# Attention scores from a two-part float32r split, two heads side by side in row tiles of 64

## The chip, the cores and the metric

The kernel runs on one core of a Trainium2 chip. TensorE (PE) multiplies, its weight loads (PEld) are listed apart, VectorE (DVE), ScalarE (ACT) and GpSimd (POOL) do the elementwise work, and SyncE's queue (SP) issues every DMA. The metric is the device time of one execution in microseconds.

## The reference

```
x  = hidden [16, 512, 128];  xn = layernorm(x)
q, k = xn @ Wq, xn @ Wk      # 16 heads of 16 features
v    = xn @ Wv               # 16 heads of 8
feature_map(z) = [1, z / 2, z x z / (4 sqrt 2)]    # so fm(q).fm(k) is a square of q.k
qk  = tril(fm(q) @ fm(k).T);  num = qk @ v;  den = fm(q) . cumsum(fm(k))
att = (num / den) @ Wo
ffn = 8 experts of 64 (top 2 of a sigmoid router, weight = mean over tokens) + a shared one of 128
out = x + att + ffn
```

The kernel takes fm(q).fm(k) as ((q.k)/4 + 1)^2 / 2 plus 1/2; it needs q.k itself with nearly full float32 precision, since the square comes after it.

## The kernel before, in words

There are 16 batches of 512 tokens. One loop body (`iteration`, rolled for batches 2 to 14) does three batches at once: the attention of batch i, the experts and the output of batch i-1, and the projections of Q and K for batch i+1.

**Projections.** Four tiles (Q and K for eight heads each, order Q0, K0, Q1, K1) are written by `project_tile`, three float32r products of 512 columns each. Each tile is split in three bf16 parts: ACT writes part 0 (`part0`, L410), DVE the rest (L555), its bf16 copy (L567) and the last part (L560). SP copies pieces of the parts into `q_stack` and `k_stack` (L216): 96 rows a head are six slots of 16 rows, `Q_SLOTS` and `K_SLOTS` say which part goes into which slot, so that one bf16 product over 96 rows sums the six products of parts that matter. An octet of heads has a stack of its own, filled by 12 DMAs; octet o of the next batch needs only tiles 2o and 2o+1.

**Attention.** Heads go in groups of four, each in five units of 1024 columns in a pair of PSUM banks; two such pairs alternate, so unit u waits for the square of unit u-2. Units 0 to 3 of a group are key blocks 3, 1 and 0 of one head (128, 384 and 512 columns), unit 4 is key block 2 of all four heads (4 x 256). ACT squares each unit into `wts` (L387), POOL zeroes what lies above the diagonal (L298, L300, L303), and `weighted` (L850) multiplies with the values, one group behind, the four heads in four column tiles of 32. ACT copies its sums out as `raw_sums` (L394).

**Order on the engines.** It is written out by hand in slots: slot u issues unit u and then what the tables `GATE_SLOTS`, `UP_SLOTS`, `PROJECT_SLOTS`, `DOWN_SLOTS` and `OUT_SLOT` assign to it; three small PSUM banks rotate through the products of experts, values, projections and output. On SP the queue of one body is, in order: stacks of octet 1 of batch i (12 DMAs), `xres`, four DMAs of the sums of batch i-1 to DRAM, `den`, `num`, `recip`, `rec`, two DMAs of the experts' choices, stacks of octet 0 of batch i+1 (12 DMAs), `out`. The sums wait for the last `raw_sums` of batch i-1, which ACT writes after unit 5 of batch i; the first unit of batch i+1 waits for all 12 DMAs of octet 0.

Of the kernel before, what the change touches and what calls it, by code (L numbers as in the profile page):

```python
# [14 lines left out]
NB, S, D = 16, 512, 128  # L15
# [13 lines left out]
PARTS = 3  # L29
Q_SLOTS = (0, 1, 2, 0, 1, 0)  # L30
K_SLOTS = (0, 0, 0, 1, 1, 2)
KROWS = F * len(Q_SLOTS)
VW = 32
LN_EPS, TOP_EPS, ATT_EPS = 1e-5, 1e-8, 1e-9
MASKS = 2 * GROUP + 1
# [13 lines left out]
V_SLOT, PROJECT_SLOTS = 2, (10, 10, 11, 11)  # L49
SEL_SLOT = 0  # L50
GATE_SLOTS, UP_SLOTS = (0, 1, 5, 6, 7), (1, 2, 5, 6, 7)
DOWN_SLOTS = (12, 15, 15, 16)
OUT_SLOT = 17
# [8 lines left out]
def moe_attention_program(nc, x, w_in, w_v, w_o, w_down, w_route, route_bias, out):  # L62
# [3 lines left out]
    with ctx:  # L66
# [6 lines left out]
        def scratch(name, shape, dt=fp32):  # L73
# [10 lines left out]
        q_st = sb("q_stack", [KROWS, NOCT, OCT, S], bf16)  # L84
        k_st = sb("k_stack", [KROWS, NOCT, OCT, S], bf16)
        qk_parts = sb("qk_parts", [P, 2 * NOCT, PARTS, S], bf16)
        rest = sb("rest", [P, 2, S])
# [70 lines left out]
        qk_ps, part0_ready, rest_ready, part1_ready, part2_ready = (sem(n) for n in (  # L158
            "qk_ps", "part0_ready", "rest_ready", "part1_ready", "part2_ready"))
# [5 lines left out]
        STACK_DMAS = 2 * len(Q_SLOTS)  # L165
# [23 lines left out]
        def _(sp):  # L189
# [13 lines left out]
            def stacks(b, o):  # L203


                if not isinstance(b, int) or b > 0:
                    sp.wait_ge(scores_ready, (b - 1) * SLOTS + 2 * UNITS * (o + 1))
                    sp.sem_inc(turns, 1)
                for n, (stack, slots) in enumerate(((q_st, Q_SLOTS), (k_st, K_SLOTS))):
                    tile = 2 * o + n  # L210
                    for part, ready in enumerate((part0_ready, part1_ready, part2_ready)):
                        sp.wait_ge(ready, b * 4 + tile + 1)
                        sp.sem_inc(turns, 1)
                        for r in range(len(slots)):
                            if slots[r] == part:
                                sp.dma_start(stack[r * F:(r + 1) * F, o], qk_parts[:, tile, part]).then_inc(stack_in[o], 16)  # L216
# [60 lines left out]
        def _(pool):  # L277
# [12 lines left out]
            def mask(b, u):  # L290
# [5 lines left out]
                if j < GROUP:  # L296
                    v = w.rearrange("p (a n) -> p a n", a=2)[:, :, 0:P]
                    nc.gpsimd.affine_select(out=v, in_=v, pattern=[[0, 2], [1, P]], **keep).then_inc(masked, 1)  # L298
                    v = w[:, 1024 - P:1024]
                    nc.gpsimd.affine_select(out=v, in_=v, pattern=[[1, P]], **keep).then_inc(masked, 1)  # L300
                else:
                    v = w.rearrange("p (a n) -> p a n", a=GROUP)[:, :, 0:P]
                    nc.gpsimd.affine_select(out=v, in_=v, pattern=[[0, GROUP], [1, P]], **keep).then_inc(masked, 1)  # L303
# [50 lines left out]
        def _(act):  # L354
# [51 lines left out]
            def part0(b, t):  # L406
                act.wait_ge(qk_ps, b * 4 + t + 1)
                if not (isinstance(b, int) and b == 0):
                    act.wait_ge(stack_in[t // 2], b * (16 * STACK_DMAS))
                nc.scalar.activation(qk_parts[:, t, 0, :], tile_bank(b, t), ACT.Copy).then_inc(part0_ready, 1)  # L410

            def part1(b, t):
                act.wait_ge(rest_ready, b * 4 + t + 1)
                nc.scalar.activation(qk_parts[:, t, 1, :], rest[:, t % 2, :], ACT.Copy).then_inc(part1_ready, 1)
# [9 lines left out]

            def iteration(i, attend, experts, project):
                f, n = i - 1, i + 1
                first, second, final = (isinstance(i, int) and i == k for k in (0, 1, NB))
# [3 lines left out]
                for u in range(SLOTS):  # L431
                    if attend:
                        square(i, u)
                    if first:
                        for q, slot in enumerate(LOGIT_SLOT):
                            if u == slot:
                                quad_out(q)
                            if u == slot + 1:
                                logits_out(q)
                        if u in PAIR_SLOT:  # L440
                            transposed(PAIR_SLOT.index(u))
                        if u in SIGMOID_SLOT:
                            sigmoids(SIGMOID_SLOT.index(u))
                        if u == FIRST_V_SLOT:
                            v_out(i)
                        if u == ROOT_SLOT:
                            root(2)
                    if u == UNITS - 1 and attend and experts:
                        v_out(i)
                    if u % UNITS == 0 and attend:  # L450
                        if u < 2 * UNITS:
                            if experts:
                                sums_out_of_psum(f, NG - 2 + u // UNITS)
                        else:
                            if first and u == 2 * UNITS:
                                act.wait_ge(w_split, 1)
                            sums_out_of_psum(i, u // UNITS - 2)
                    if experts and u in GATE_SLOTS:
                        silu(f, GATE_SLOTS.index(u))
                    if second and u == SEL_SLOT:  # L460
                        act.wait_ge(selT_ps, 1)
                        nc.scalar.activation(selT[:].rearrange("p q n -> p (q n)"), ps_x[0][:],
# [613 lines left out]
```

## Time and profile before

| | us |
|---|---|
| median of 3 runs | 675.8 (673.91 to 684.6) |
| profiled execution | 668.26 |
| its span | 666.5 |
| busy: PE / PEld | 597.1 / 384.3 |
| busy: ACT / DVE / POOL | 445.1 / 374.9 / 268.0 |
| bytes moved by DMA | 87.31 MB, 131 GB/s on average |

Busy time is what an engine spends in instructions. A busy PE is not PE at its peak, since products are pipelined; the distance between two starts tells more than a duration. The granted clock is a share of 2.4 GHz, and the DMA share is the mean over 16 engines of the time that packets take, which can pass 1 when packets overlap.

### The profile page before, as it was taken

What the parts mean: (1) busy time and instruction counts of PE and PEld (TensorE: products, weight loads), DVE (VectorE), ACT (ScalarE), POOL (GpSimd) and SP (SyncE); (2) the same over time, 40 slices, a digit from 0 to 9 for tenths busy, and PEclk for the clock granted to TensorE, in tenths of its full rate; (3) what the DMA queues carried; (4) which work ended last, traced back from release to release, by engine and by line L of the source; (5) the groups of instructions that cost most, each with busy time, mean ns of one, the idle gap of its engine ahead of it and who ended that gap; (6) DMA issues with size and microseconds to landing.
All of it is one profiled execution on the core that took longest, in us unless ns stands there. A gap on an engine that the chain in (4) does not pass through costs nothing.

```text
span 666.5 us, 15113 instructions
## 1 busy us (share of the span) xinstructions
PE 597.1 (90%) x4808; PEld 384.3 (58%) x4808; DVE 374.9 (56%) x712; ACT 445.1 (67%) x582; POOL 268.0 (40%) x626
## 2 busy tenths in 40 slices
PE   2187876999999999999999999999999999899996
PEld 1154344656666665756656665656566666557565
DVE  6979867546463727355464637274554646273324
ACT  1267865676767677776767677686867776676841
POOL 5346423444443434344443444344443434343420
PEclk9687999999999999999999999999999999999999
DMA  6796495787979696969798796969689897959532
GB/s 213 105 194 80 60 132 108 115 116 172 115 161 137 132 139 137 145 119 166 104 164 122 147 131 144 139 128 158 94 178 117 159 130 127 160 103 167 98 66 59
DMA packets 95683, 87.31 MB, mean 131 GB/s; under 512 B 13808, under 2 KB 88816, under 8 KB 95088
## 3 DMA queue, kind: packets, MB, share of 16 engines
q1 hardware_dynamic: 95664, 87.08, 79.9%
q8 instruction: 10, 0.16, 0.1%
q14 instruction: 9, 0.07, 0.1%
HBM read 27.14 MB, written 9.57 MB: 55 GB/s over the span
## 4 chain that ended last, share of the span: by engine, by line
PE 57%; DMA 15%; SPq 10%; DVE 7%; issue 5%; ACT 5%; ACTq 0%; DVEq 0%
PE ps_av L850 16%; PE ps_s L825 14%; PE ps_x L864 7%; SPq L216 7%; PE ps_x L806 5%; PE ps_x L807 5%; PE ps_x L808 5%; DMA k_stack<-qk_parts 5%; DMA sums<-raw_sums 3%; DMA xnT<-in_x 3%; ACT qk_parts L410 2%; PE ps_x L883 2%; PE ps_x L871 2%; DVE stat L508 1%; ACT raw_sums L394 1%
## 5 line engine op out<-in xcount | busy, mean ns | idle before, releaser
L387 ACT ACTIVATE wts<-ps_s 128x1024 f32<-128x1024 f32 x320 | 322.1, 1028 | 144.7 <-PE ps_s L825 144.7
L298 POOL TENSOR_SCALAR_AFFINE_SELECT wts<-wts 128x256 f32<-128x256 f32 x256 | 115.5, 451 | 341.3 <-ACT wts L387 341.3
L825 PE MATMUL ps_s<-q_stack,k_stack 96*128 96x128 bf16 (+3 forms) x1024 | 185.0, 303 | 23.2 <-DMA k_stack<-qk_parts 19.5
L850 PE MATMUL ps_av<-wts,v_padded 128*32 128x512 f32 (+3 forms) x2048 | 152.2, 438 | 0.8 <-ACT raw_sums L394 0.8
L825 PEld LDWEIGHTS ps_s<-q_stack,k_stack 96*128 96x128 bf16 x1024 | 74.3, 98 | 100.3 <-ACT wts L387 42.5
L575 DVE TENSOR_TENSOR hid<-ps_x,sil 128x512 f32<-128x512 f32 x80 | 55.3, 691 | 113.0 <-ACT sil L404 72.2
L850 PEld LDWEIGHTS ps_av<-wts,v_padded 128*32 128x32 f32 x2048 | 57.6, 110 | 78.5 <-issue 76.0
L300 POOL TENSOR_SCALAR_AFFINE_SELECT wts<-wts 128x128 f32<-128x128 f32 x256 | 94.0, 367 | 0.0
L806 PE MATMUL ps_x<-xa_hi,w_hi 128*128 128x512 f32 x176 | 85.1, 483 | 5.4 <-DVE hid L575 4.8
L864 PE MATMUL ps_x<-wd,hid 128*128 128x128 f32 x640 | 80.4, 277 | 9.0 <-DVE rest L555 7.5
L864 PEld LDWEIGHTS ps_x<-wd,hid 128*128 128x128 f32 x640 | 77.5, 192 | 18.4 <-issue 13.4
L807 PE MATMUL ps_x<-xa_hi,w_lo 128*128 128x512 f32 x176 | 69.7, 396 | 0.0
L808 PE MATMUL ps_x<-xa_lo,w_hi 128*128 128x512 f32 x176 | 69.6, 395 | 0.0
L404 ACT ACTIVATE sil<-ps_x 128x512 f32<-128x512 f32 x80 | 48.8, 610 | 12.3 <-PE ps_x L808 10.7
L555 DVE TENSOR_TENSOR rest<-ps_x,qk_parts 128x512 f32<-128x512 f32 x60 | 41.1, 685 | 19.7 <-ACT qk_parts L410 19.7
L303 POOL TENSOR_SCALAR_AFFINE_SELECT wts<-wts 128x512 f32<-128x512 f32 x64 | 46.0, 719 | 12.8 <-ACT wts L387 11.3
L689 DVE TENSOR_TENSOR_SCAN cum<-ones,ps_x 128x512 f32<-128x512 f32 x16 | 19.5, 1220 | 49.2 <-PE ps_x L808 49.2
L582 DVE TENSOR_TENSOR hid<-hid,chosen 128x512 f32<-128x512 f32 x64 | 43.6, 681 | 5.7 <-DMA chosen<-choices 5.7
L560 DVE TENSOR_TENSOR qk_parts<-rest,qk_parts 128x512 bf16<-128x512 f32 x64 | 44.8, 701 | 2.3
L742 DVE TENSOR_TENSOR y<-ps_x,xres 128x512 f32<-128x512 f32 x16 | 11.1, 691 | 57.9 <-PE ps_x L871 57.9
L806 PEld LDWEIGHTS ps_x<-xa_hi,w_hi 128*128 128x128 f32 x176 | 33.3, 189 | 16.5 <-DVE hid L575 5.8
L394 ACT ACTIVATE raw_sums<-ps_av 128x512 f32<-128x512 f32 x64 | 38.1, 595 | 3.4 <-PE ps_av L850 3.4
(129 smaller groups left out, 562.6 us busy)
## 6 DMA issues: line engine op xcount, KB each, us to landing
q_stack<-qk_parts SPq DMA_DIRECT2D x192, 128.0 KB, 4.4
k_stack<-qk_parts SPq DMA_DIRECT2D x192, 128.0 KB, 6.0
chosen<-choices SPq DMA_DIRECT2D x32, 256.0 KB, 4.3
sums<-raw_sums SPq DMA_DIRECT2D x64, 72.0 KB
xres<-in_x SPq DMA_DIRECT2D x16, 256.0 KB, 7.7
num<-sums SPq DMA_DIRECT2D x16, 256.0 KB, 3.3
rec<-recip SPq DMA_DIRECT2D x16, 256.0 KB, 3.3
out<-y SPq DMA_DIRECT2D x16, 256.0 KB, 2.4
```

What stands on the lines that cost most here:

```text
L216: sp.dma_start(stack[r * F:(r + 1) * F, o], qk_parts[:, tile, part]).then_inc(stack_in[o], 16)
L298: nc.gpsimd.affine_select(out=v, in_=v, pattern=[[0, 2], [1, P]], **keep).then_inc(masked, 1)
L300: nc.gpsimd.affine_select(out=v, in_=v, pattern=[[1, P]], **keep).then_inc(masked, 1)
L387: nc.scalar.activation(wts[:, g % 2, j, :], ps_s[:, u % 2, :], ACT.Square, bias=1.0, scale=0.25).then_inc(squares_ready, 1)
L404: nc.scalar.activation(sil[:, j % 2, :], B_G[j][:], ACT.Silu).then_inc(silu_ready, 1)
L575: nc.vector.tensor_tensor(hid[:, j, :], B_U[j][:], sil[:, j % 2, :], ALU.mult).then_inc(hid_ready, 1)
L806: nc.tensor.matmul(bank, w_hi[:, col:col + P], hi[:], start=True, stop=False)
L807: nc.tensor.matmul(bank, w_lo[:, col:col + P], hi[:], start=False, stop=False)
L808: return nc.tensor.matmul(bank, w_hi[:, col:col + P], lo[:], start=False, stop=True)
L825: return nc.tensor.matmul(dst, k_st[:, o, h, key * P:(key + 1) * P], q_st[:, o, h, key * P:S], start=True, stop=True)
L850: last = nc.tensor.matmul(ps_av[32 * j:32 * j + VW, key * P:S], vp[:, key, g * GROUP + j, :], w, start=(n == 0), stop=(n == 3))
L864: nc.tensor.matmul(B_OUT[:, tok], hid[:, j, tok], wd_s[:, j, :], start=(c == 0 and j == 0), stop=False, skip_group_check=True)
```

## The change

Q and K are split in two float32r parts instead of three bf16 parts: `qk_hi` on ACT, `qk_lo` on DVE. A head then takes three slots, 48 rows. Heads go in pairs: one lies in rows 0 to 47, its partner in rows 64 to 111, and `pair` issues one product for each, into different PSUM banks. A tile now holds eight heads of one side of the pairs, so both stacks need all four tiles; a stack is filled by 12 DMAs of the same 128 KB, each from 64 partitions of a part into 16 rows of a stack, four blocks of 2 KB in a row. The units have the same 1024 columns: 2 x 512 (key block 0 of a pair), 2 x 384 + 2 x 128, and 4 x 256. On PE and ACT the slots give way to sections (units 0 and 1, units 2 and 3, unit 4), with other work between the sections. POOL masks the units by their new layout, with 7 instructions a group instead of 9.

```diff
-PARTS = 3
-Q_SLOTS = (0, 1, 2, 0, 1, 0)
-K_SLOTS = (0, 0, 0, 1, 1, 2)
+PARTS = 2
+Q_SLOTS = (0, 1, 0)
+K_SLOTS = (0, 0, 1)
+ROW_TILE = 64
+SECTIONS = ((0, 1), (2, 3), (4,))
-        q_st = sb("q_stack", [KROWS, NOCT, OCT, S], bf16)
+        q_st = sb("q_stack", [P, HEAD_PAIRS, S], fp32r)
...
-                for n, (stack, slots) in enumerate(((q_st, Q_SLOTS), (k_st, K_SLOTS))):
-                    tile = 2 * o + n
-                    for part, ready in enumerate((part0_ready, part1_ready, part2_ready)):
+                for tile in range(2 * NOCT):
+                    a, n = divmod(tile, 2)
+                    stack, slots = ((q_st, Q_SLOTS), (k_st, K_SLOTS))[n]
+                    for part, ready in enumerate((qk_hi_ready, qk_lo_ready)):
                         sp.wait_ge(ready, b * 4 + tile + 1)
...
-                                sp.dma_start(stack[r * F:(r + 1) * F, o], qk_parts[:, tile, part]).then_inc(stack_in[o], 16)
+                                row = a * ROW_TILE + r * F
+                                sp.dma_start(stack[row:row + F, half].bitcast(fp32),
+                                             qk_parts[o * I:(o + 1) * I, tile, part].bitcast(fp32)).then_inc(stack_in[o], 16)
...
+            def qk_lo(b, t):
+                dve.wait_ge(qk_hi_ready, b * 4 + t + 1)
+                nc.vector.tensor_tensor(qk_parts[:, t, 1, :], tile_bank(b, t), qk_parts[:, t, 0, :].bitcast(fp32),
+                                        ALU.subtract).then_inc(qk_lo_ready, 1)
...
+                def pair(k, key, lo):
+                    for a in range(2):
+                        rows = slice(a * ROW_TILE, a * ROW_TILE + KROWS)
+                        last = nc.tensor.matmul(ps_s[:, u % 2, a * S + lo:a * S + lo + S - key * P],
+                                                k_st[rows, 2 * g + k, key * P:(key + 1) * P],
+                                                q_st[rows, 2 * g + k, key * P:S], start=True, stop=True)
+                    return last
+                if j == GROUP:
+                    pair(0, 2, 0)
+                    last = pair(1, 2, 2 * P)
+                elif j % 2 == 0:
+                    last = pair(j // 2, 0, 0)
                 else:
-                    for jj in range(GROUP):
-                        last = chunk(g * GROUP + jj, 2, ps[:, jj * 256:(jj + 1) * 256])
+                    pair(j // 2, 1, 0)
+                    last = pair(j // 2, 3, 3 * P)
...
+                    elif g == 2 and part == 0:
+                        if project:
+                            projection(0)
+                            projection(1)
+                            projection(2)
```

On PE, in the rolled body, the third group of a batch (units 10 to 13) with the projections began in the kernel before like this; `ps_s` is the scores, `ps_x` the projections:

```order
L825 MATMUL ps_s<-q_stack,k_stack 128x128
L825 MATMUL ps_s<-q_stack,k_stack 128x384
L825 MATMUL ps_s<-q_stack,k_stack 128x512
L919 REGISTER_ALU
L806 MATMUL ps_x<-xb_hi,w_hi 128x512
L807 MATMUL ps_x<-xb_hi,w_lo 128x512
L808 MATMUL ps_x<-xb_lo,w_hi 128x512
L934 REGISTER_ALU
L806 MATMUL ps_x<-xb_hi,w_hi 128x512
L807 MATMUL ps_x<-xb_hi,w_lo 128x512
L808 MATMUL ps_x<-xb_lo,w_hi 128x512
```

and a section of the changed kernel reads like this (the end of a `weighted`, two units, and the first products beside them):

```order
L857 MATMUL ps_av<-wts,v_padded 32x256 x4
L829 MATMUL ps_s<-q_stack,k_stack 128x512 x2
L829 MATMUL ps_s<-q_stack,k_stack 128x384 x2
L829 MATMUL ps_s<-q_stack,k_stack 128x128 x2
L809 MATMUL ps_x<-xa_hi,w_hi 128x512
L810 MATMUL ps_x<-xa_hi,w_lo 128x512
L811 MATMUL ps_x<-xa_lo,w_hi 128x512
```

One unit stood between products before; two units stand between them now, six products in row tiles of 64, between products that use 128 rows.

On ACT the second place is where the sums of a batch leave PSUM for the last time, early in the next batch. Before (from the values' copy on; L387 is a square, L394 the copy of the sums, L404 a silu):

```order
L422 ACTIVATE v_padded<-ps_x2 128x64x8
L384 REGISTER_ALU
L387 ACTIVATE wts<-ps_s 128x1024
L391 REGISTER_ALU
L394 ACTIVATE raw_sums<-ps_av 128x512
L397 REGISTER_ALU
L404 ACTIVATE sil<-ps_x1 128x512
```

and now (L389 is the square, L396 the copy of the sums, L406 a silu):

```order
L421 ACTIVATE v_padded<-ps_x 128x64x8
L386 REGISTER_ALU
L389 ACTIVATE wts<-ps_s 128x1024
L386 REGISTER_ALU
L389 ACTIVATE wts<-ps_s 128x1024
L393 REGISTER_ALU
L396 ACTIVATE raw_sums<-ps_av 128x512
L399 REGISTER_ALU
L406 ACTIVATE sil<-ps_x 128x512
```

One more square stands ahead of the copy of the sums.

## Rows read from the trace of the kernel before

**Rows 1.** The page: busy time by engine, and the chain by engine.
```profile
PE 597.1 (90%) x4808; PEld 384.3 (58%) x4808; DVE 374.9 (56%) x712; ACT 445.1 (67%) x582; POOL 268.0 (40%) x626
PE 57%; DMA 15%; SPq 10%; DVE 7%; issue 5%; ACT 5%; ACTq 0%; DVEq 0%
```
**Rows 2.** Waits in total: who waited for whom, us, times, longest.
```profile
PE ps_s L825 <- DMA k_stack<-qk_parts: 19.5, 6, 14.7
PEld ps_x L806 <- DVE rest L555: 11.3, 13, 0.9
```
**Rows 3.** Timeline, start us, us, engine: first units of two successive batches.
```profile
312.58 0.17 PEld L825 LDWEIGHTS ps_s<-q_stack,k_stack 96*128 96x128 bf16 x3 [1.33 <-DMA k_stack<-qk_parts]
...
349.98 0.17 PEld L825 LDWEIGHTS ps_s<-q_stack,k_stack 96*128 96x128 bf16 x3 [1.24 <-DMA k_stack<-qk_parts]
```
**Rows 4.** Timeline between them: from the last weighted sums to the stacks' DMAs.
```profile
321.79 0.60 ACT L422 ACTIVATE v_padded<-ps_x 128x512 f32<-128x512 f32 x1 [0.88 <-PE ps_av L850]
...
322.28 1.02 ACT L387 ACTIVATE wts<-ps_s 128x1024 f32<-128x1024 f32 x1
...
323.19 0.60 ACT L394 ACTIVATE raw_sums<-ps_av 128x512 f32<-128x512 f32 x1
...
323.81 2.57 SPq L241 DMA_DIRECT2D sums<-raw_sums  x4
...
329.59 0.35 SPq L244 DMA_DIRECT2D den<-sums  x1
...
334.44 1.50 SPq L222 DMA_DIRECT2D chosen<-choices  x2
...
336.30 3.88 SPq L216 DMA_DIRECT2D q_stack<-qk_parts  x6
...
340.39 3.84 SPq L216 DMA_DIRECT2D k_stack<-qk_parts  x6
```
**Rows 5.** Timeline of PE in the same batches: what each kind of work takes.
```profile
313.74 0.39 PE L806 MATMUL ps_x<-xa_hi,w_hi 128*128 128x512 f32 x1
...
314.44 0.61 PE L825 MATMUL ps_s<-q_stack,k_stack 96*128 96x128 bf16 x3
...
316.73 1.06 PE L883 MATMUL ps_x<-wv,xv 128*128 128x128 f32 x8
...
318.32 1.05 PE L825 MATMUL ps_s<-q_stack,k_stack 96*128 96x128 bf16 x7
...
319.30 2.36 PE L850 MATMUL ps_av<-wts,v_padded 128*32 128x512 f32 x32
...
321.59 0.17 PEld L825 LDWEIGHTS ps_s<-q_stack,k_stack 96*128 96x128 bf16 x3 [0.41 <-issue]
...
340.57 2.42 PEld L864 LDWEIGHTS ps_x<-wd,hid 128*128 128x128 f32 x20
```
**Rows 6.** Windows of core 0: us, busy (x instructions) of PE, PEld, DVE, ACT, POOL; PEclk, DMA share, GB/s.
```profile
18.00:20.00 2.00, 1.46 (x5) 0.82 (x3) 1.90 (x8) 0.04 (x1) 1.02 (x2) 1.00 0.77 168
26.00:28.00 2.00, 0.00 (x0) 0.00 (x0) 2.00 (x11) 0.00 (x0) 0.00 (x0) 0.50 1.13 103
...
306.00:308.00 2.00, 2.00 (x19) 1.90 (x18) 0.00 (x0) 1.31 (x2) 0.65 (x2) 1.00 1.16 135
```
**Rows 7.** Groups by form: busy us, mean ns, idle before.
```profile
L825 PEld LDWEIGHTS ps_s<-q_stack,k_stack 96*128 96x128 bf16 x1024 | 74.3, 98 | 100.3 <-ACT wts L387 42.5 <-issue 39.6 <-DMA k_stack<-qk_parts 7.3
...
L560 DVE TENSOR_TENSOR qk_parts<-rest,qk_parts 128x512 bf16<-128x512 f32 x64 | 44.8, 701 | 2.3
...
L807 PEld LDWEIGHTS ps_x<-xa_hi,w_lo 128*128 128x128 f32 x176 | 33.5, 190 | 5.6
...
L567 DVE CAST qk_parts<-rest 128x512 bf16<-128x512 f32 x60 | 26.9, 449 | 2.1
```
**Rows 8.** Timeline of PE in the first batch.
```profile
34.19 1.01 PE L825 MATMUL ps_s<-q_stack,k_stack 96*128 96x128 bf16 x3 [14.73 <-DMA k_stack<-qk_parts]
...
54.54 1.11 PE L783 MATMUL ps_x<-ident,num 128*128 128x128 f32 x4 [3.13 <-DVE rest L555]
```

More of the change, by code:

```diff
@@ L430, in iteration @@
                     sums_out_of_psum(f, NG - 1)
[L431 to L453, printed above, removed]
-                        else:
[L455 to L462, printed above, removed]
-                                             ACT.Copy).then_inc(selT_ready, 1)
-                    if project:
-                        for t, slot in enumerate(FIRST_PROJECT_SLOTS if first else PROJECT_SLOTS):
-                            if u == slot:
-                                part0(n, t)
@@ new lines, in iteration @@
+                for g in range(NG):
+                    for section in SECTIONS:
+                        for j in section:
+                            if attend:
+                                square(i, g * UNITS + j)
+                        if first:
+                            for j in section:
+                                beside_first(g * UNITS + j)
+                            if g > 1 and section[0] == 0:
+                                if g == 2:
+                                    act.wait_ge(w_split, 1)
+                                sums_out_of_psum(i, g - 2)
+                        else:
+                            beside(i, attend, experts, project, g, SECTIONS.index(section))
@@ L471, in _ @@
             for t in range(4):
-                part0(0, t)
-                if t > 0:
-                    part1(0, t - 1)
-            part1(0, 3)
+                qk_hi(0, t)
             root(1)
@@ new lines, in iteration @@
+                for g in range(NG):
+                    for section in SECTIONS:
+                        for j in section:
+                            if attend:
+                                scores(i, g * UNITS + j)
+                        if section[-1] == GROUP:
+                            if g == 0 and experts and not final:
+                                weighted(f, NG - 1)
+                            elif g > 0 and attend:
+                                weighted(i, g - 1)
+                        if first:
+                            for j in section:
+                                beside_first(g * UNITS + j)
+                        elif section[-1] != GROUP:
+                            beside(g, SECTIONS.index(section))
```

271 lines of the change are left out of this document (142 added, 129 removed).

## The prediction

> **What bounds the kernel now.** I read the page first, then the waits, then the timeline of one batch, then the DMA share by windows. The page says PE 90% busy, ACT 67%, DVE 56%, and a chain that is PE for 57% and DMA with its issues for 25% [rows 1]. The waits show that PE also waits, in the rolled body at one place above all: the first unit of a batch waits for the stacks [rows 2, 3]. So two loops close on one batch at nearly the same length, 37.40 us from 312.58 to 349.98.
>
> The loop of PE, from [rows 5]: three float32r products of 512 columns take 0.70 (313.74 to 314.44), and a batch has 15 such triples, 10.5. The experts' down products take 2.42 for ten, so 4.8 for 20. Values take 1.06, the attention output about the same. A `weighted` takes 2.29 (319.30 to 321.59), four make 9.2. Two units of scores take 0.98 (318.32 to 319.30), of which their 2048 columns at the granted 2.4 GHz are 0.85; I put 0.45 for a unit alone, 20 make 9.0. The sum is 35.6; with the 1.3 of the stacks' wait and two short waits for DVE it makes 37.4.
>
> The loop through the DMA queue, from [rows 3, 4]: the first unit at 312.58; the last weighted sums of the batch before are copied out after one square, done at 323.79 (+11.2); the sums to DRAM and back, the reciprocal and the choices take until 336.30 (+12.5); SP issues 12 DMAs until 344.23 (+7.9); the last lands at 349.98 (+5.75). Nothing of this is PE's speed except inside the first 11.2. It is the loop that decides, by 1.3 us.
>
> **The change, part by part.** *Scores on PE.* Columns a batch stay 20,480, but if the two row tiles run side by side they cost half: 4.3 us instead of 8.5 at the granted clock. Against that stand 64 weight loads, 98 ns each in bf16 and 190 ns in float32 forms [rows 7]. What a float32 load costs in a stream is bounded by the down products: 20 loads, each with a product of 128 columns, in 2.42, so 0.12 each [rows 5]. If the loads of a pair go one after the other, each of 32 pairs costs at least 0.24, 7.7 a batch; if they overlap too, 4.3; if the row tiles do not run side by side, the 9.0 of today. The nearest row is the stream of down loads: I take 7.7, a saving of 1.3, bounds 0 and 4.7.
>
> *Changes of the tile form.* Today PE changes it 8 times a batch, into and out of `weighted`. What that costs: the two units ahead take 0.98 for 0.85 of columns, so 0.13; `weighted` takes 2.29 for 5,120 columns, 2.13, so 0.16 [rows 5]. Now each section is entered and left, and `weighted` lies between two forms: six changes a group, 24 a batch, 16 more. At 0.14 each that is 2.2. After a change to full float32 loads the first load of 0.19 [rows 7] may lie open as well: 0.33 each, 5.3. I take 0.2, 3.2. A change might also cost nothing that the gap to the next wait did not hold: low end 0.
> The Trainium skill (TensorEngine Tiling (Array Packing), Key Properties) says that changing the tiling mode drains TensorE; the two gaps above, 0.13 and 0.16, agree. It is the rule that speaks against this change, and the units in twos lessen it.
>
> PE's sum becomes 35.6 - 1.3 + 3.2 = 37.5, bounds 30.9 and 40.9. The halved columns are mostly given back.
>
> *ACT.* It loses nothing in the rolled body: `qk_hi` replaces `part0`, 20 squares of 1.02 stay. But with units in twos the copy of the last sums stands behind two squares instead of one [rows 4]. The squares are what waits behind `v_padded`, which itself waits for `weighted` to end, so the second square of 1.02 is fully open. In the third group, one raw copy and three `qk_hi` follow two squares, and projection 3 waits for `qk_lo` of tile 0: two squares, four copies of 0.6 and a DVE instruction of 0.7 end about 4.6 after the group's start, while PE is there at about 3.6. That replaces the two waits for L555 that PE has now (0.9 and shorter, [rows 2]), so I set it at 0.
>
> *DVE.* Two instructions a tile go, 0.70 and 0.45 [rows 7], 4.6 us a batch. DVE is not the bound; the cover is everything. What is left of the split (one subtraction a tile) is now ahead of `cum` and `att`, and the fourth waits for projection 3. `att` moves back behind projection 3, but its one reader, the attention output, is issued only in the last section of the fourth group, some 5 us later: cost 0.
>
> *POOL.* 7 masks instead of 9 a group, same elements, 40% busy: 0.
>
> *SP and the DMAs.* Still 12 DMAs of 128 KB a stack, 24 a batch. The stacks of the next batch now wait for all four tiles, but the queue comes to them only after the choices, about 24.8 after the first unit; the third group starts about 18 after it and its tile 3 is split some 8.4 later (four squares, five copies and the subtraction), so 26.4, and its pieces are the last of 12 issued over 7.9: cost 0. The packets are 2 KB instead of 1 KB. The DMAs fill the engines from the first stack on: share 1.16 at 135 GB/s [rows 6]. 12 DMAs are 1.573 MB, and from the first issue to the last landing they take 13.68 (115 GB/s). No row has stacks in packets of 2 KB. Two rows bound the rate: while only Q's first pieces moved, into rows 0, 48 and 80, it was 168 GB/s at a share of 0.77; while K's moved, into rows 0, 16, 32 and 48, it was 103 at 1.13. So where the rows lie counts. At 168 it is 9.4 plus about 2 to land, 2.3 less than now; at 103 it is 15.3, 1.6 more. The new order (rows 0, 32, 16, then 0, 16, 32) is more like K's, the larger packets speak the other way: I take no change, 0.
>
> *Sum.* The DMA loop: 37.4 + 1.0 = 38.4, against PE's 37.5 plus its waits. The two loops are then about equal; the DMA loop decides where the waits stay under 0.9. From the first unit of batch 1 to that of batch 15 there are 14 such steps: +14.4. *Ahead of the loop*, PE waits 14.7 for the first stack and 3.1 for a split on DVE [rows 8]; the shorter split gives back part of both: one bf16 copy and one part for each of the tiles in the way, 1.15 each, two or three of them: -3, bounds 0 and -7. Together +11. On the profiled execution of 668.3 that is 680; on the median of 675.8 it is 687, on which scale all times below stand (the median lies 7.5 above the profiled execution).
>
> **The rivals.**
> *Faster: the stacks land sooner.* If packets of 2 KB carry more, the DMA phase is 2.3 shorter, and if pairs and changes of form are cheap PE's sum is about 33 plus 1 of waits. The loop is then 37.4 + 1.0 - 2.3 = 36.1 or a little under: 14 x -1.3 - 3 = -21, 655; with both at their ends 640. For it: the DMA engines are full where stacks move, 1.16 and 1.13 [rows 6]. Against it: the copy of the sums is later. It decides once the phase is over 1.7 shorter. Chance 0.24.
> *Slower: the changes of form make PE the bound.* At 0.33 each and one microsecond of waits, PE's loop is 35.6 - 1.3 + 5.3 + 1 = 40.6; halfway to it, 39.5: +26, 702; at the end 718. For it: gaps of 0.13 and 0.16 were seen with small or fast loads only. Decides from 0.19 a change, with that microsecond of waits. Chance 0.17.
> *Slower: the row tiles do not run side by side,* so the change does not do what it says. Scores stay at 9.0 while 3.2 are added, with 1 of waits 39.8: +31, 707. No row shows row tiles; `weighted` shows four column tiles, but no gain can be read from it. Chance 0.07.
> *Slower: the pieces crowd.* Tiles 0 and 1 go to rows 0 to 47 only, tiles 2 and 3 to rows 64 to 111. At 103 GB/s the phase is 1.6 longer: +2.6 a batch, +33, 709. For it: K's row of 103. Against it: 135 in the steady stretch with both kinds mixed. Chance 0.14.
> By the Trainium skill (SBUF — State Buffer, Door 1: The DMA port swizzle), 16 rows reach 4 of 16 ports, and an estimate from its 436 GB/s gives 109 GB/s for a DMA by itself. The 103 of K's row agrees.
>
> **How the numbers follow.** The forecast (the DMA loop, one square longer) has 0.38 and 687, its own range 675 to 698. Faster 0.24, form changes 0.17, no concurrency 0.07, crowding 0.14. Leaving out the last 0.08 of the fast case and about 0.1 of the slow ones, the range is 650 to 711. 2% is about what this measurement can tell from no change: 662.3 to 689.3. Faster takes 0.22 of the fast case; the forecast gives about 0.26 to no change and 0.12 to slower; the ends of the other cases add 0.06 to no change; slower is 0.46.
>
> **What would show it.** Right: the first unit of a batch still waits for the stacks, by a microsecond or less; two squares between `v_padded` and the copy of the sums; some 38.4 from batch to batch; starts within a pair of score products far closer than 0.2, and loads at about 0.24 a pair. Wrong: no wait for the stacks and a batch under 36.5 (then the DMA phase shrank: look for the rate with stacks alone, and for the last landing); gaps of 0.3 at each section on PE; second products of a pair that start 0.2 after the first. It would also be wrong if the first batches shrink by much more than 7.

## The result: 706.4 us, 4.7% slower

The changed kernel took 706.39 us (median of 4 runs, 705.03 to 713.22) against 676.62 for the kernel before in the same session. The ratio is 1.0474 with a 95% interval of 1.0384 to 1.0564. The profiled run took 705.03, its span is 703.1, where the kernel before had a span of 666.5. Executions fall in a fast or a slow state; the ratios compare fast ones, and the trace of `raw_first` is of a slow one. The two traces lie 36.6 apart and the medians 29.8: the trace of the kernel before is of an execution 8.4 under its median, that of the changed one of an execution 1.4 under. The tables below belong to these two executions.

The page of the changed kernel: busy time by engine, and the chain by engine (the rows that answer to [rows 1]).
```profile
PE 602.7 (86%) x4808; PEld 397.3 (57%) x4808; DVE 308.8 (44%) x588; ACT 439.2 (62%) x578; POOL 220.1 (31%) x498
PE 35%; DMA 25%; SPq 21%; issue 9%; DVE 5%; ACT 4%; ACTq 0%; DVEq 0%
```
DVE and POOL have clearly less to do, as the diff says. PE's share of the span fell from 90% to 86%, and in the chain PE went from 57% to 35% while DMA and its issues went from 25% to 46%. So the time was not lost in PE's products. What PE waits for says where (who waits for whom, us in total, times, longest), first over the whole span, then from the first unit of batch 2 to that of batch 15:
```profile
PE ps_s L829 <- DMA k_stack<-qk_parts: 49.3, 14, 14.5
PE ps_s L829 <- DMA k_stack<-qk_parts: 32.9, 12, 4.5
PE ps_x L809 <- DVE qk_parts L574: 7.9, 13, 0.6
```
The same stretch of the kernel before:
```profile
PE ps_x L864 <- DVE rest L555: 5.8, 13, 0.5
PE ps_x L806 <- DVE rest L555: 5.7, 13, 0.4
PE ps_s L825 <- DMA k_stack<-qk_parts: 4.5, 4, 2.1
```
From batch 2 to batch 14 the kernel before waited for the stacks in 4 of 13 batches, the changed one in 12, and seven times as long in total.

The starts of a batch's first unit, read from the timeline, give the length of each step. Between batch 2 and batch 15 lie 13 steps:

| | before | after | difference |
|---|---|---|---|
| first unit of batch 2 | 128.82 | 137.99 | +9.2 |
| 13 steps | 480.5 (36.96 each) | 506.4 (38.95 each) | +25.9 (1.99 each) |
| from there to the end of the span | 57.2 | 58.7 | +1.5 |

And a step falls into three parts, means of 13:

| | before | after |
|---|---|---|
| first unit to first DMA of the sums | 11.22 | 12.84 |
| that DMA to the first stack DMA | 12.40 | 12.42 |
| first stack DMA to the next first unit | 13.32 | 13.71 |

The second part did not move. The third is not the same thing in both rows: it ends with the DMAs only where PE waits for them, and the kernel before mostly did not wait. Taken from the first stack DMA to the landing of the last, which the traces hold too, the DMA phase is 12.71 before and 13.66 after, +0.95 on the mean of 13. The first part shows two things. ACT's timeline of a batch at the full clock (start us, us, line), where [rows 4] had one square between `v_padded` and the copy of the sums:
```profile
379.64 0.60 ACT L421 ACTIVATE v_padded<-ps_x 128x512 f32<-128x512 f32 x1 [1.35 <-PE ps_av L857]
380.13 1.94 ACT L389 ACTIVATE wts<-ps_s 128x1024 f32<-128x1024 f32 x2
381.94 0.61 ACT L396 ACTIVATE raw_sums<-ps_av 128x512 f32<-128x512 f32 x1
```
Two squares now (x2), the first part is 11.96 in such a batch: +0.74. But in 6 of the 13 batches it is 13.5 to 14.8. These are two successive first units, and the windows behind them (us, busy of PE, PEld, DVE, ACT, POOL; then the granted clock, DMA share, GB/s):
```profile
370.62 0.74 PE L829 MATMUL ps_s<-q_stack,k_stack 48*128 48x512 f32 x6 [1.59 <-DMA k_stack<-qk_parts]
...
407.59 0.74 PE L829 MATMUL ps_s<-q_stack,k_stack 48*128 48x512 f32 x6 [1.58 <-DMA k_stack<-qk_parts]
```
```profile
371.62:374.62 3.00, 3.00 (x17) 2.13 (x16) 1.60 (x2) 3.00 (x5) 1.18 (x3) 1.00 1.08 180
408.59:411.59 3.00, 3.00 (x9) 2.22 (x7) 1.22 (x1) 2.65 (x4) 1.18 (x3) 0.51 1.07 188
```
PE is busy in both windows, but behind the second wait the granted clock is 0.51, the lower of its two levels (1.2 instead of 2.4 GHz), and PE issues 9 instructions in the time of 17. The batch then needs 13.5 until its sums leave. From batch 2 to batch 15 the kernel before had a clock of 1.00 throughout (the first of these two windows; the second is the same stretch of the changed kernel, 0.97):
```profile
128.82:609.32 480.50, 464.22 (x3813) 300.12 (x3810) 253.86 (x414) 345.06 (x442) 199.78 (x469) 1.00 0.86 138
137.99:644.39 506.40, 463.66 (x3814) 307.70 (x3810) 199.32 (x310) 341.83 (x442) 158.68 (x364) 0.97 0.77 131
```
Of the 1.62 that the first part grew, 0.74 is the square and 0.88 the clock.

Ahead of the body, where 9.2 were lost, the wait for a split on DVE, 3.1 in [rows 8], is 5.4, and between 60 and 131 us the granted clock was 1.00 before and 0.85 after:
```profile
PE ps_x L786 <- DVE qk_parts L574: 5.4, 1, 5.4
```
```profile
60.00:131.00 71.00, 58.11 (x484) 34.51 (x476) 51.83 (x111) 46.63 (x65) 25.77 (x60) 1.00 0.72 104
60.00:131.00 71.00, 55.46 (x408) 32.03 (x401) 41.36 (x91) 41.73 (x60) 19.04 (x43) 0.85 0.60 100
```

### The profile page after: what moved, and what is told of

It reads as the page before. It is cut to its first block, busy times and chain, and to the rows that moved or that the text cites. A ratio compares the mean times of both kernels' runs of the same rounds, so it can differ in the third digit from the quotient of the medians.

```text
span 703.1 us, 14924 instructions
## 1 busy us (share of the span) xinstructions
PE 602.7 (86%) x4808; PEld 397.3 (57%) x4808; DVE 308.8 (44%) x588; ACT 439.2 (62%) x578; POOL 220.1 (31%) x498
## 4 chain that ended last, share of the span: by engine, by line
PE 35%; DMA 25%; SPq 21%; issue 9%; DVE 5%; ACT 4%; ACTq 0%; DVEq 0%
SPq L215 16%; DMA k_stack<-qk_parts 12%; PE ps_av L857 9%; PE ps_s L829 7%; DMA sums<-raw_sums 6%; PE ps_x L809 6%; PE ps_x L811 4%; PE ps_x L810 4%; DMA den<-sums 2%; PE ps_x L871 2%; DMA recip<-denr 2%; SPq L222 2%; PE ps_x L889 2%; ACT wts L389 2%; SPq L241 2%
## 5 line engine op out<-in xcount | busy, mean ns | idle before, releaser
L389 ACT ACTIVATE wts<-ps_s 128x1024 f32<-128x1024 f32 x320 | 315.4, 1035 | 179.7 <-PE ps_s L829 179.0
L829 PE MATMUL ps_s<-q_stack,k_stack 48*128 48x512 f32 (+3 forms) x1024 | 131.6, 355 | 52.9 <-DMA k_stack<-qk_parts 49.3
L857 PE MATMUL ps_av<-wts,v_padded 128*32 128x512 f32 (+3 forms) x2048 | 155.9, 446 | 0.8 <-ACT raw_sums L396 0.8
L829 PEld LDWEIGHTS ps_s<-q_stack,k_stack 48*128 48x128 f32 x1024 | 84.5, 192 | 123.7 <-issue 49.7
L301 POOL TENSOR_SCALAR_AFFINE_SELECT wts<-wts 128x256 f32<-128x256 f32 x128 | 52.6, 411 | 291.6 <-ACT wts L389 291.6
L305 POOL TENSOR_SCALAR_AFFINE_SELECT wts<-wts 128x256 f32<-128x256 f32 x256 | 99.0, 411 | 63.3 <-ACT wts L389 63.3
L857 PEld LDWEIGHTS ps_av<-wts,v_padded 128*32 128x32 f32 x2048 | 58.7, 112 | 76.4 <-issue 68.5
L871 PE MATMUL ps_x<-wd,hid 128*128 128x128 f32 x640 | 84.5, 285 | 5.3 <-issue 3.9
L871 PEld LDWEIGHTS ps_x<-wd,hid 128*128 128x128 f32 x640 | 77.3, 196 | 12.6 <-issue 6.6
L811 PE MATMUL ps_x<-xa_lo,w_hi 128*128 128x512 f32 x176 | 73.7, 419 | 0.0
L810 PE MATMUL ps_x<-xa_hi,w_lo 128*128 128x512 f32 x176 | 73.3, 416 | 0.0
L574 DVE TENSOR_TENSOR qk_parts<-ps_x,qk_parts 128x512 fp32r<-128x512 f32 x60 | 39.0, 687 | 41.3 <-ACT qk_parts L413 41.3
L406 ACT ACTIVATE sil<-ps_x 128x512 f32<-128x512 f32 x80 | 48.0, 628 | 11.7 <-PE ps_x L811 10.0
L748 DVE TENSOR_TENSOR y<-ps_x,xres 128x512 f32<-128x512 f32 x16 | 11.1, 692 | 90.4 <-PE ps_x L878 90.4
L396 ACT ACTIVATE raw_sums<-ps_av 128x512 f32<-128x512 f32 x64 | 38.7, 605 | 3.9 <-PE ps_av L857 3.9
L811 PEld LDWEIGHTS ps_x<-xa_lo,w_hi 128*128 128x128 f32 x176 | 35.3, 201 | 8.6
```

The costliest lines, as they stand in the source:

```text
L389: nc.scalar.activation(wts[:, g % 2, j, :], ps_s[:, u % 2, :], ACT.Square, bias=1.0, scale=0.25).then_inc(squares_ready, 1)
L406: nc.scalar.activation(sil[:, j % 2, :], B_G[j][:], ACT.Silu).then_inc(silu_ready, 1)
L810: nc.tensor.matmul(bank, w_lo[:, col:col + P], hi[:], start=False, stop=False)
L811: return nc.tensor.matmul(bank, w_hi[:, col:col + P], lo[:], start=False, stop=True)
L829: last = nc.tensor.matmul(ps_s[:, u % 2, a * S + lo:a * S + lo + S - key * P], k_st[rows, 2 * g + k, key * P:(key + 1) * P], q_st[rows, 2 ...
L857: last = nc.tensor.matmul(ps_av[32 * j:32 * j + VW, key * P:S], vp[:, key, g * GROUP + j, :], w, start=(n == 0), stop=(n == 3))
```

## The experiments

The theory: a batch is as long as the loop over the copy of the sums, SP's queue and the landing of the stacks. PE's own work got shorter, and that does not help. The loop got longer by the square, and PE's longer wait in it lowers its clock, so that the group on the loop runs slowly. The rivals: PE is the bound through its changes of tile form; the row tiles do not run side by side; ScalarE; the rate of the pieces. Lengths of a batch below are the mean of those 13 steps in each trace unless said otherwise; ratios are to the kernel before, run beside.

**The copy back between the squares** (`raw_mid`).
```diff
                         for j in section:
                             if attend:
                                 square(i, g * UNITS + j)
+                            if attend and not first and g == 1 and j == 0:
+                                sums_out_of_psum(f, NG - 1)
...
-                if attend and part == 0:
+                if attend and part == 0 and g != 1:
```


> The changed kernel, with one copy moved on ScalarE: the last sums of the batch before leave PSUM after the first of the two squares of the second group, as in the kernel before, and no longer after both. Theory (the loop over the sums, the DMA queue and the stacks sets the length of a batch, and the square ahead of the copy lies open in it): the copy comes 0.75 us earlier, 14 times, -10; PE then waits less for the stacks, and if that keeps its clock up where it now falls, up to another -13: 682 to 696 against the 706 of the changed kernel. Rival A (PE is the bound, through the changes of tile form): the copy hides nothing, 703 to 709. Rival B (only the rate of the stacks' pieces counts): the same, 703 to 709, as the stacks would start earlier but PE's first unit still waits as long as now.

It took 687.4, ratio 1.0208 (1.0147 to 1.0270). One copy moved by one square gave back more than half of the loss. A batch is 37.43. The copy in ACT's timeline:
```profile
370.21 1.02 ACT L389 ACTIVATE wts<-ps_s 128x1024 f32<-128x1024 f32 x1
371.12 0.60 ACT L396 ACTIVATE raw_sums<-ps_av 128x512 f32<-128x512 f32 x1
371.59 1.04 ACT L389 ACTIVATE wts<-ps_s 128x1024 f32<-128x1024 f32 x1
```
The first part is 11.06 in a batch at the full clock (0.90 less), and the slow clock now comes in 4 of 13 batches. Of the 1.5 a batch that were gained 0.9 is the square, 0.3 the clock, 0.3 a stack phase of 13.43. Both rivals said no change; they fall as causes of this part.

**PE kept at work while it waits** (`warm`).
```diff
+                if u == 0 and not (isinstance(b, int) and b < 2):
+                    for _ in range(10):
+                        nc.tensor.matmul(ps_s[:, 0, 0:S], w_hi[:, 0:P], w_hi[:, 0:S], start=True, stop=True)
                 if u % (2 * UNITS) == 0:
                     pe.wait_ge(stack_in[o], ...)
```


> The changed kernel, with ten products of 512 columns (2.3 us at the full clock) that nobody reads, issued by PE just ahead of its wait for the stacks of each batch from the third on. Theory (PE stands for 2 to 5 us there, its granted clock then is 0.5 to 0.64 in the first group of about half the batches, and that group lies on the loop, +1.5 to +2.8 each time, 0.94 a batch on the mean): the granted clock stays at 1.0 behind the first units, the sums leave 11.96 after the first unit in every batch, 690 to 697 against 706. Rival A (PE is the bound): 13 times 2.3 us more, +30, 736. Rival B (the lower clock is not from the wait): 704 to 708, and the clock falls in as many batches as now.

696.6, ratio 1.0343 (1.0280 to 1.0406): more work for PE made the kernel faster. Its timeline at a first unit:
```profile
329.76 0.83 PE L860 MATMUL ps_av<-wts,v_padded 128*32 128x128 f32 x16
330.52 2.59 PE L825 MATMUL ps_s<-w_hi 128*128 128x512 f32 x10
333.04 0.73 PE L832 MATMUL ps_s<-q_stack,k_stack 48*128 48x512 f32 x6
```
The granted clock is 1.00 in the three microseconds behind the first unit of every batch from the third on, and the first part is 11.98 in each of them, where it was 12.84 on the mean: the whole 0.88 of the clock came back. The batch falls from 38.95 to 38.18. Eight of its 13 steps are 37.8 to 37.9 with no wait for the stacks, which is 35.37 of PE's loop (below) and 2.5 for the ten products: there PE is the bound, and the ten products took back some of what they had given.

**A third of the pieces** (`few_pieces`). From batch 1 on only the first piece of each tile is loaded, 4 DMAs a half stack in place of 12. The other rows of the stacks keep the parts of batch 0, so this kernel leaves out the scores of later batches; the counts that PE and ACT wait for follow.
```diff
-                            if slots[r] == part:
+                            if slots[r] == part and (r == 0 or isinstance(b, int) and b == 0):
...
```


> The changed kernel, with only 4 of the 12 DMAs of a half stack from the second batch on (the first piece of each tile; the other rows keep the parts of batch 0, so the scores of later batches are not the reference's). Nothing else changes: the same products, waits and order. Theory (the DMA queue's loop decides, PE has 34.8 us of work in a batch): SP issues 5.4 us less and the last piece lands 5 us earlier; the wait for the stacks goes, a batch takes 35 to 36 in place of 38.95, 14 times -3 to -4: 650 to 664 against 706. Rival A (PE is the bound through its changes of form): 700 to 707. Rival B (ScalarE, 26 us busy in a batch but with its order of copies behind two squares): no wait for stacks any more but a batch of 37 to 38 all the same, 680 to 692.

654.4, ratio 0.9726 (0.9679 to 0.9772), a batch of 35.37. This is PE's loop alone now, 34.76 of work and a wait of 0.6 for `qk_lo`. One such batch, and one of the kernel before in which PE had no wait for the stacks (windows as above):
```profile
347.79:383.16 35.37, 34.76 (x298) 23.08 (x295) 15.36 (x24) 26.23 (x34) 12.12 (x28) 1.00 0.45 84
```
```profile
386.55:423.13 36.58, 35.70 (x297) 23.09 (x294) 19.57 (x32) 26.56 (x34) 15.38 (x37) 1.00 0.86 139
```
So the change took 1.2 us a batch off PE's loop (36.57 to 35.37), and ScalarE's order of copies costs nothing by itself. The rivals that make PE or ScalarE the bound of the changed kernel fall. The timeline also prices a section of scores:
```profile
347.79 0.73 PE L829 MATMUL ps_s<-q_stack,k_stack 48*128 48x512 f32 x6
348.45 0.50 PE L809 MATMUL ps_x<-xa_hi,w_hi 128*128 128x512 f32 x1
348.79 0.40 PE L810 MATMUL ps_x<-xa_hi,w_lo 128*128 128x512 f32 x1
349.03 0.40 PE L811 MATMUL ps_x<-xa_lo,w_hi 128*128 128x512 f32 x1
```
Two units take 0.66 up to the next product (0.98 in [rows 5]). The first product behind them holds the second back for 0.34 in place of 0.24. A single unit takes 0.43.

**Both products of a pair from the same rows** (`one_tile`).
```diff
-                        rows = slice(a * ROW_TILE, a * ROW_TILE + KROWS)
+                        rows = slice(0, KROWS)
```


> The changed kernel, with both products of a pair of heads taken from the rows of the first row tile (so one head of each pair is computed twice and the other left out; as many products and weight loads as before). They can no longer run side by side. Theory (in the changed kernel the two row tiles do run side by side, which saved PE about 4.3 us a batch that it now spends in waiting for the stacks): a unit takes 0.43 to 0.5 instead of 0.39 or less, the units of the first eleven microseconds add 1 to 1.5 to the loop, the other units take what PE has of slack: 14 times 1 to 2.3, 720 to 738 against 706. Rival (they do not run side by side as it is): 703 to 709 and the same starts of products.

726.4, ratio 1.0820 (1.0754 to 1.0886), a batch of 39.79; 8 of the 13 steps are 39.60 to 39.62, and PE has next to no waits in them. The same section:
```profile
383.21 1.25 PE L829 MATMUL ps_s<-q_stack,k_stack 48*128 48x512 f32 x6
384.39 0.50 PE L809 MATMUL ps_x<-xa_hi,w_hi 128*128 128x512 f32 x1
```
1.18 for two units instead of 0.66. A batch of 39.62 is 4.25 longer than the 35.37 of `few_pieces`, and 10,240 columns at 2.4 GHz are 4.27. That the two agree so closely is partly chance: 35.37 holds a wait of 0.6 for `qk_lo` that is gone here, so the products took some 4.85 more. The columns of a pair did run side by side, in full, and 0.6 comes on top; it may be the weight loads, which no run takes apart.

**The price of a change of form** (`forms`, `forms_control`), both on `few_pieces`, where PE's time is the batch's. One execution of each.
```diff
+                if j in (1, 3) and not (isinstance(b, int) and b < 2):     # (2, 4) in forms_control
+                    nc.tensor.matmul(ps_s[:, u % 2, 0:P], w_hi[:, 0:P], w_hi[:, 0:P], start=True, stop=True)
```


> The kernel few_pieces (where PE alone sets the batch, 35.37 us), with one more product that nobody reads, 128 columns in the full form, between the two units of each section of twos: 8 a batch. Each brings its own time and two more changes of the tile form, 16 a batch, as many as the prediction counted. Read as the batch length in the trace against its twin forms_control, where the same 8 products stand behind work that has the full form already. Forecast of the prediction (0.2 a change): 3.2 longer than the twin, bounds 0 and 5.3. Now, from the products' starts in few_pieces (first start behind a section 0.34 after its predecessor in place of 0.235): about 0.1 a change, 1.6 longer than the twin.

> The kernel few_pieces, with 8 products of 128 columns a batch that nobody reads, ahead of the third and the fifth unit of each group, where PE comes from full-form work: no change of form more. If a product with its load costs what one of the down products does, 0.12, the batch is 36.3; if its load is hidden, 0.05 each and 35.8.

They took 690.1 and 655.1; the batches are 38.21 and 35.71, all 13 steps within 0.03. The difference, 2.50 for 16 changes, is 0.156 each. That is what the batch pays, and not yet what a change takes: the twin still waits for `qk_lo` in each batch, and `forms` has no such wait any more (waits of PE in the body of `forms_control`):
```profile
PE ps_x L809 <- DVE qk_parts L574: 7.2, 13, 0.6
```
With this 0.6 added a change takes 0.19, close to the prediction's 0.2 and twice the 0.1 that I now expected. In the first part, which ends before that wait, the same comes out: 12.89 against 12.10, 0.79 for the four changes there. The timelines of `forms` and of its twin:
```profile
360.57 0.50 PE L831 MATMUL ps_s<-q_stack,k_stack 48*128 48x512 f32 x2
361.00 0.33 PE L824 MATMUL ps_s<-w_hi 128*128 128x128 f32 x1
361.26 0.50 PE L831 MATMUL ps_s<-q_stack,k_stack 48*128 48x384 f32 x4
361.69 0.50 PE L809 MATMUL ps_x<-xa_hi,w_hi 128*128 128x512 f32 x1
```
```profile
348.73 0.22 PE L824 MATMUL ps_s<-w_hi 128*128 128x128 f32 x1
348.88 0.74 PE L831 MATMUL ps_s<-q_stack,k_stack 48*128 48x512 f32 x6
```
Two units split by the product take 1.12 (360.57 to 361.69) instead of 0.66; the same product behind others of its form costs the batch 0.04 (0.34 for 8), its load hidden.

**The copy ahead of both squares** (`raw_first`), the same in the kernel before (`before_first`), and with the down weights' products early (`raw_first_weigh`).
```diff
+                        if attend and not first and g == 1 and section[0] == 0:
+                            sums_out_of_psum(f, NG - 1)
                         for j in section:
                             if attend:
                                 square(i, g * UNITS + j)
...
+                    if second:
+                        weigh_down()          # raw_first_weigh only
                     qk_lo(n, 1)
                     qk_lo(n, 2)
                     qk_lo(n, 3)
-                    if second:
-                        weigh_down()
```


> The changed kernel, with the copy of the last sums of the batch before moved ahead of both squares of the second group. Theory (loop of sums, DMA queue and stacks; PE's own loop is 35.37 as the run with a third of the pieces showed): the copy waits only for the weighted sums, first unit to sums falls from 11.96 to 10.2 to 10.9, then 12.4 and 13.2 as before: 36.0 a batch, PE waits 0.6 for the stacks and its clock stays at 1.00; 14 times -2.95, 665, range 658 to 672. Rival A (the clock falls all the same, whatever the wait): 672 to 680. Rival B (the two squares that now stand behind the copy hold PE at the third unit of the group, as weighted sums and squares are one chain): the gain of the copy is given back, 683 to 690.

> The kernel before, with the same copy moved ahead of the first square of its second group. Theory (its batch of 36.6 to 37.4 is this DMA loop too, with PE's own loop at 36.1 to 36.4 just under it): the wait for the stacks goes, 0.4 to 1.0 a batch, 14 times: -6 to -14, ratio 0.98 to 0.99 to the kernel before. Rival (PE or ScalarE alone bound the kernel before): within 0.4% of it.

> As the run before it, and in batch 1 the eight products that weigh the down matrices stand on VectorE ahead of the splits of tiles 1 to 3, as in the kernel before, and no longer behind them. Theory (9 us of the loss arose ahead of the loop, of it the first down products waited 3.85 us for these eight, and the lower clock behind it cost about as much again): 3 to 7 us less than raw_first. Rival (the loss ahead of the loop is the choices' way and the squares of batch 0): within 1 us of raw_first.

`raw_first`: 669.0, ratio 0.9967 (0.9922 to 1.0012); the first part of a batch at the full clock is 10.14, as in the trace of `raw_first_weigh`. The whole loss is gone. `before_first`: 665.5, ratio 0.9938 (0.9902 to 0.9973), less than I expected. The reason stands in its trace: 10 of 13 steps are 36.56 to 36.58, with no wait for the stacks:
```profile
385.32:421.89 36.57, 35.68 (x293) 23.08 (x294) 20.00 (x32) 26.54 (x34) 15.32 (x36) 1.00 0.86 139
```
The kernel before was bound by PE already, so a shorter DMA loop has little to give there.

`raw_first_weigh`: 663.5, ratio 0.9883 (0.9806 to 0.9960), a batch of 36.05. In the changed kernel PE stood at the first down products of batch 1 (PE's timeline), since the eight weighings are queued on DVE behind a split that waits for projection 3 and its copy on ACT (DVE's):
```profile
117.70 0.63 PE L811 MATMUL ps_x<-xb_lo,w_hi 128*128 128x512 f32 x1
122.18 2.48 PE L871 MATMUL ps_x<-wd,hid 128*128 128x128 f32 x10 [3.85 <-issue]
```
```profile
119.00 0.69 DVE L574 TENSOR_TENSOR qk_parts<-ps_x,qk_parts 128x512 fp32r<-128x512 f32 x1 [2.03 <-ACT qk_parts L413]
119.61 2.47 DVE L665 TENSOR_SCALAR wd<-wd,wmean 64x128 f32<-64x128 f32 x8
```
This wait is gone, and the first unit of batch 2 came at 131.74 instead of 137.99. But `forms` had it at 131.33 without this edit, with a clock of 0.96 between 120 and 130, where the changed kernel had 0.56:
```profile
120.00:130.00 10.00, 7.82 (x53) 4.58 (x53) 3.61 (x10) 1.19 (x2) 0.64 (x1) 0.56 0.63 99
```
In the kernels of the changed form this point lies anywhere from 131 to 140 (142.44 in `warm`, behind its ten products, and 144.77 in `one_tile`, which has more work). `few_pieces`, the same kernel as `forms` up to there, had it at 135.61. So how much of the 5.5 us between the medians is the edit, and how much a clock that falls or doesn't, is not settled; the intervals of the two ratios overlap.

**The pieces in another order** (`mix_first_weigh`), **the choices behind the stacks** (`chosen_late`), and both (`chosen_late_mix`), all three on `raw_first_weigh`. Of the first edit the loops alone are shown.
```diff
-                for tile in range(2 * NOCT):
...
-                    for part, ready in enumerate((qk_hi_ready, qk_lo_ready)):
...
+                for step in range(len(Q_SLOTS)):
+                    for tile in range(2 * NOCT):
...
-                    load_chosen(i)
+                    if not project:
+                        load_chosen(i)
                 if project:
                     stacks(n, 0)
+                if attend and experts and project:
+                    load_chosen(i)
```


> As raw_first_weigh, with the twelve pieces of a half stack in another order: the first piece of all four tiles, then the second of all, then the third, so that pieces in a row go to rows 0, 0, 64, 64, then 32, 16, 96, 80, then 16, 32, 80, 96. Theory (pieces into neighbouring rows crowd, which makes the stack phase 12.4 to 15.7 where 8.2 of issuing and 3 of landing would do): the phase falls by 0.5 to 1.5, PE stops waiting for stacks, a batch takes PE's 35.4: 2 to 9 less than raw_first_weigh. Rival A (the order is nothing, the bytes are what takes the time): within 2 us. Rival B (the second parts are ready later than the queue is, so the queue stands): 2 to 8 more.

> As raw_first_weigh, and SP loads the choices of the next experts behind the twelve pieces of the first half stack, no longer ahead of them. Theory (the loop of sums, queue and stacks still decides now and then: PE waited for the stacks ten times in raw_first_weigh, 0.4 to 3): the pieces are issued 1.3 or more earlier and have the DMA engines to themselves, so PE's own 35.4 decides in every batch: 14 times -0.7 to -0.9 against raw_first_weigh, 650 to 655, ratio to the kernel before 0.965 to 0.98. Rival A (the pieces wait for the split of the fourth tile then, which comes no earlier): within 3 of raw_first_weigh. Rival B (the choices come too late for the hidden products they are multiplied into): a new wait on VectorE, 5 to 15 more.

> As chosen_late, with the twelve pieces in the mixed order of mix_first_weigh. If the pieces' order matters: PE waits less for the stacks, 1 to 5 less than chosen_late. If the fourth tile's split is what the queue stands for now, the mixed order meets it at the fourth piece in place of the tenth: 5 to 15 more. If the bytes alone count and PE is the bound: within 1.

The order alone: 662.4, ratio 0.9846 (0.9753 to 0.9939), not to be told from `raw_first_weigh`; a batch of 35.91. The choices behind the stacks: 652.6, ratio 0.9683 (0.9637 to 0.9729), the fastest of all and 3.2% under the kernel before, with a batch of 35.40, PE's own length. The stack DMAs start 11.1 behind the sums in place of 12.75, and in the body the wait is gone but for one of 0.6 (waits of PE from 165 us to 640; then the window of one batch):
```profile
PE ps_s L834 <- DMA k_stack<-qk_parts: 0.6, 1, 0.6
```
```profile
344.21:379.54 35.33, 34.72 (x299) 23.11 (x295) 15.36 (x24) 26.23 (x34) 12.13 (x28) 1.00 0.91 146
```
Both together: 659.0, ratio 0.9794 (0.9744 to 0.9843), 6.4 more than without the new order. Its twelve pieces take 8.5 to 9.2 to issue in nearly all batches instead of 8.2. The timeline of SP's queue and ACT shows where it stands: the fourth piece is of the fourth tile, whose first part ACT writes only then.
```profile
336.45 0.55 SPq L217 DMA_DIRECT2D q_stack<-qk_parts  x1
337.40 0.69 ACT L418 ACTIVATE qk_parts<-ps_x 128x512 fp32r<-128x512 f32 x1
...
338.18 0.55 SPq L217 DMA_DIRECT2D k_stack<-qk_parts  x1
```
In the body PE waited for the stacks six times, 2.9 in all. From batch 2 to batch 15 that makes a difference of 2.6. The first unit of batch 2 is 3.4 later, 135.57 against 132.21: at the first unit of batch 1 both kernels with the new order waited for the stacks, 5.1 here and 4.6 in `mix_first_weigh`, where the others had no wait.

## Why the prediction was right in sign and short in size

The range held the time and slower was the likeliest case, yet +11 of the 30 us of loss is little more than a third. The range reached up to 711 for the sake of three slower rivals at 702 to 709, and it was none of them that came; that it held 706 is in part luck. By its steps:

- **What bounds the kernel before: the step that failed first.** The prediction read the two loops from one batch, 312.58 to 349.98, which is one of the long ones: 37.40 where the mean is 36.96 and 8 of 13 are 36.56 to 36.58 without any wait for the stacks. PE decided in most batches. The DMA loop lay just under it: 11.22 + 12.40 + a DMA phase of 12.71 make 36.3 on the mean.
- **Changes of form, 16 at 0.2, +3.2:** right, 0.19 each and +3.0, of which the batch of `forms` paid 2.5.
- **Scores on PE, 7.7 taken:** too high. PE's work without waits went from 35.7 to 34.76 though the changes of form added 3.0, so the scores fell by about 4, from the 9.0 of the prediction to 5. The 20 units have 4.27 of columns side by side; the loads of a pair overlap too, which was the prediction's case with a bound of 4.3.
- **PE's sum, 37.5 (30.9 to 40.9):** 35.37, the 0.6 of the wait for `qk_lo` in it; the error is that of the scores. It was forecast that PE and DMA loop would be about equal. PE is 3.6 us shorter than the batch: 2.7 of that it waits at the stacks, and 0.9 it loses to the lower clock. That is where the gain of the change went.
- **One more square open, +1.0:** right in place and sign, measured 0.74 to 0.90.
- **The wait of projection 3 for `qk_lo`, set at 0 net:** it is there, 0.6 in each batch, in place of the two of 0.4 to 0.5 of before.
- **DMA phase, 0:** +0.95 from the first issue to the last landing in these two traces, inside the bounds of -2.3 and +1.6. 0.3 of it is issuing, 8.2 instead of 7.9 for twelve; why the rest came is open. The phase varies from batch to batch, 11.0 to 15.0 before and 12.4 to 15.7 after; its mean is 12.77 in `before_first` and 13.0 to 13.5 in the other traces of the changed form with all pieces in the first order. So it did get longer, by less than the 1.6 of the rival of crowding pieces, and whether by crowding is not shown; another order of rows (12.6 in `mix_first_weigh`, 13.0 in `raw_first_weigh`) changed less than the scatter.
- **PE's clock: no term at all.** 0.88 a batch, 11.4 over 13 steps. The prediction forecast a wait of 1 us or less; there were waits of 1.3 to 4.5.
- **The start, -3 (0 to -7):** it is +9.2, outside the bounds. The first unit waits 14.5 as before and is 0.25 later (34.44); the other wait of [rows 8] grew from 3.1 to 5.4 instead of shrinking with the split. The weighings wait behind a split, for 3.9, and the clock is at its lower level for much of 115 to 130, where it was 1.00 before. The shares of these are open.

The DMA loop thus went from 36.3 to 12.84 + 12.42 + 13.66 = 38.9, and the batch is 38.95. That the prediction's 38.4 comes near it is luck, since two errors partly cancel: it began 1.1 too high, at one long batch, and left out the clock and the longer DMA phase, 1.8 together. The growth of a batch was forecast as 1.0 and is 1.99. The forecast's case (the DMA loop decides, a square longer) was the one that came, with two more causes beside it; the rivals of the changes of form and of tiles that do not run side by side were refuted by `few_pieces` and `one_tile`. The rule cited from the Trainium skill on TensorEngine Tiling (Array Packing), Key Properties, that a change of mode drains TensorE, agrees with the 0.19 of `forms`. The same section says that "Different tiles can execute LdWeights and Matmul in parallel", and the 0.66 against 1.18 of `one_tile` agrees; it would have led to the lower end of the scores term.

## What to carry to other kernels

Take a loop's length from all its turns, not from one: the wait that looked like the bound was there in 4 of 13. Work taken off an engine that another loop runs beside turns into a wait; before counting the gain, move what stands at the head of that other loop forward (here one copy ahead of two squares, and the stacks' DMAs ahead of a load that nobody needs yet: with the early weighings together 7.6% between the changed kernel and `chosen_late`). And a wait on PE may cost more than its length, since the group behind it can run at half the clock; if that group is on the loop, the cost comes back in each turn.

## What the runs showed of the hardware

- The length of the wait just ahead does not tell by itself whether the clock falls: ahead of 370.62 and of 407.59 PE stood for the same 1.6 us, and the windows behind them had 1.00 and 0.51; a wait of 2.85 ahead of 447.36 left it at 1.00.
- Ten products that nobody reads, in the wait, kept it at 1.00 and made the kernel 1.3% faster.
- Two row tiles with float32r weights of 48 rows ran their columns side by side in full: without it a batch's products took some 4.85 more, of which 4.27 are the columns. Each change of form took 0.19, of which the batch paid 0.156.
